# Keys innermost in a first layer's state, and another order of v and q units in a second layer

### What is the reference?

```python
# first layer: 16 heads of 8 channels, cumulative along the sequence
Q, K = relu(q), relu(k)
kv_state = jnp.einsum('blhd,blhm->blhdm', K, v)
kv_cumsum = jnp.cumsum(kv_state, axis=1)
k_cumsum = jnp.cumsum(K, axis=1)
numerator = jnp.einsum('blhd,blhdm->blhm', Q, kv_cumsum)
denominator = jnp.einsum('blhd,blhd->blh', Q, k_cumsum)[..., None]
out = numerator / (denominator + EPS)
...
# second layer: 64 heads of 64 channels, attention among the heads of each token
q = jax.nn.relu(q) * SCALE
k = jax.nn.relu(k)
kv = jnp.einsum('bsid,bsjd->bsdj', k, v)
out = jnp.einsum('bsid,bsdj->bsij', q, kv)
q_norm = jnp.einsum('bsid,bsd->bsi', q, k.sum(axis=2))
out = out / (q_norm[..., None] + EPS)
return out.reshape(b, s, h * h) @ Wo + bo
```

### Which lines change?

In layer 0 the last two axes of three tiles change places, and the operands of four operations follow. In layer 1 the q units stand between v units, ScalarE evacuates whole q units, the output product comes in two blocks of 32 heads, after v2 and after q3, and the copy of its result, the transpose back, the residual and a part of the next norm move to other units.

```diff
-        kv = sb("l0_kv", [P, 2, 2, H0, D0, V0])
-        cum = sb("l0_cum", [P, 2, H0, D0, V0])
-        prod = sb("l0_prod", [P, 2, H0, D0, V0])
+        kv = sb("l0_kv", [P, 2, 2, H0, V0, D0])
+        cum = sb("l0_cum", [P, 2, H0, V0, D0])
+        prod = sb("l0_prod", [P, 2, H0, V0, D0])
...
-            flat = "p h d m -> p (h d) m"
-            return (prod[:, t].rearrange(flat), cum[:, t].rearrange(flat), qk[:, par, t, 0:D].unsqueeze(2).to_broadcast([P, D, V0]))
+            q = qk[:, par, t, 0:D].rearrange("p (h d) -> p h d", d=D0)
+            return prod[:, t], cum[:, t], q.unsqueeze(2).to_broadcast([P, H0, V0, D0])
...
-                            kv[:, par, t], k.unsqueeze(3).to_broadcast([P, H0, D0, V0]),
-                            v1[:, par, t].unsqueeze(2).to_broadcast([P, H0, D0, V0]), ALU.mult))
+                            kv[:, par, t], k.unsqueeze(2).to_broadcast([P, H0, V0, D0]),
+                            v1[:, par, t].unsqueeze(3).to_broadcast([P, H0, V0, D0]), ALU.mult))
...
-                    sums_done.mark(dve.tensor_reduce(nd[:, t], prod[:, t].rearrange("p h d m -> p h m d"), AX.X, ALU.add))
+                    sums_done.mark(dve.tensor_reduce(nd[:, t], prod[:, t], AX.X, ALU.add))
...
-    WO_AFTER = (2, 3, 5, 6)
+    WO_AFTER = (("v", 2), ("q", 3))
...
-            seq += [("v", u) for u in range(UNITS)]
-            seq += [("q", u) for u in range(UNITS)]
+            seq += [("v", 0), ("v", 1), ("v", 2), ("v", 3), ("q", 0), ("v", 4), ("q", 1), ("v", 5), ("q", 2), ("q", 3), ("q", 4),
+                    ("v", 6), ("q", 5), ("q", 6), ("v", 7), ("q", 7)]
...
-    BY = {"act": ("att", "ks", "q"), "dve": ("att", "turn", "k0", "v", "k", "q"), "pe": EVERY}
+    BY = {"act": ("att", "ks", "q"), "dve": ("att", "turn", "k0", "v", "k"), "pe": EVERY}
...
-                        if par == 0:
-                            last = act.activation(qa[half(ab), :, heads_of(u, par), :].rearrange("p t c s -> p c t s"), ps,
-                                                  ACT.Relu, scale=SCALE)
+                        last = act.activation(qa[half(ab), :, heads_of(u, par), :].rearrange("p t c s -> p c t s"), ps,
+                                              ACT.Relu, scale=SCALE)
...
-                            if u == 0 and (not isinstance(g, int) or g >= 0):
+                            if u == 4 and (not isinstance(g, int) or g >= 0):
                                 copy_output(g)
...
-                            if (w, u) == ("q", 0):
+                            if (w, u) == ("v", 6):
                                 turn_back(g)
...
-                    after = None if isinstance(g, int) and g < 0 else ("q", 2) if has(g, 1) else places(g)[-1]
+                    after = None if isinstance(g, int) and g < 0 else ("v", 7) if has(g, 1) else places(g)[-1]
...
-                        if has(g, 3) and (w, u) == ("v", 6):
+                        if has(g, 3) and (w, u) == ("v", 5):
                             normalise(g + 3)
```

More of the change, by code:

```diff
@@ L496, in sums @@
                         cum_ps_done.wait(act, 6 * n + 3 * t + k + 1)
-                        cum_done.mark(act.copy(cum[:, t, heads].rearrange("p h d m -> p (h d m)"), cum_ps[:, k, 0:width]))
+                        cum_done.mark(act.copy(cum[:, t, heads].rearrange("p h m d -> p (h m d)"), cum_ps[:, k, 0:width]))
                 def attended(n):
@@ L572, in sums @@
                         pe.matmul(cum_ps[:, k, 0:width], upto_sb[:, :],
-                                  kv[:, par, t, heads].rearrange("p h d m -> p (h d m)"), start=True, stop=False)
+                                  kv[:, par, t, heads].rearrange("p h m d -> p (h m d)"), start=True, stop=False)
                         cum_ps_done.mark(pe.matmul(
                             cum_ps[:, k, 0:width], last_sb[:, :],
-                            cum[:, 1 - t, heads].rearrange("p h d m -> p (h d m)"), start=False, stop=True))
+                            cum[:, 1 - t, heads].rearrange("p h m d -> p (h m d)"), start=False, stop=True))
                 def attended(n):
@@ L1136, in attend @@
                         wait_evacuated(pe, "act", g - 1, at(g - 1, "q", UNITS - 1))
-                        wait_evacuated(pe, "dve", g - 1, at(g - 1, "q", UNITS - 1))
+                        wait_evacuated(pe, "dve", g - 1, at(g - 1, "v", UNITS - 1))
                         ks_col_done.wait(pe, g + 1)
@@ L1181, in body @@
                         if not isinstance(g, int) or g >= 0:
-                            if w == "v" and u in WO_AFTER:
-                                output(g, WO_AFTER.index(u))
+                            if (w, u) in WO_AFTER:
+                                output(g, WO_AFTER.index((w, u)))
                             if isinstance(g, int) and g == LAST and (w, u) == ("att", NB - 1):
@@ L1255, in values @@
                     evac["dve"].mark(last)
[L1257 to L1264, removed]
                 def attend(g, n, k):
@@ L1300, in body @@
                             values(g, n, u)
-                        elif w == "q":
-                            queries(g, n, u)
                         elif w in ("k", "k0"):
```

### What does the profiler show before the change?

The page is one execution under the profiler, slowest core; times in us unless marked ns, Lnnn a source line. Parts: engine busy times, 40 slices in busy tenths (PEclk is TensorE's granted clock), DMA queues, the critical chain, the costliest instruction groups (busy, mean ns, idle before and its releaser), DMA issues. The chain is left out here.

```text
span 3343.1 us, 92216 instructions
## 1 busy us (share of the span) xinstructions
PE 2846.0 (85%) x37618; PEld 2449.5 (73%) x37618; DVE 2808.3 (84%) x5724; ACT 1057.5 (32%) x2488; POOL 875.3 (26%) x920
## 2 busy tenths in 40 slices
PE   4767677369999999999999999999999985888876
PEld 2333333269998998999899899899989985788622
DVE  5999999778888888888888888888888873777599
ACT  2333333212233223223222322322322232555344
POOL 3555556302111111211111111121111121222166
PEclk8888878789999999999999999999999998989899
DMA  2000000210000000000000000000000002111133
GB/s 56 24 26 24 26 23 23 52 31 7 7 8 10 7 7 12 7 7 10 9 7 7 12 7 7 11 8 7 10 9 7 5 9 83 39 38 39 40 98 85
DMA packets 104354, 75.41 MB, mean 23 GB/s; under 512 B 8384, under 2 KB 101312, under 8 KB 103872
## 3 DMA queue, kind: packets, MB, share of 16 engines
q1 hardware_dynamic: 104000, 70.19, 7.4%
HBM read 48.21 MB, written 21.95 MB: 21 GB/s over the span
## 5 line engine op out<-in xcount | busy, mean ns | idle before, releaser
L1114 PE MATMUL l_ring<-l_hT_hi,l_w_hi 128*128 128x256 f32 x3072 | 905.4, 295 | 37.6 <-DVE l_qa L1262 21.6
L1115 PE MATMUL l_ring<-l_hT_lo,l_w_hi 128*128 128x256 f32 x3072 | 859.9, 280 | 0.0
L1116 PE MATMUL l_ring<-l_hT_hi,l_w_lo 128*128 128x256 f32 x3072 | 859.7, 280 | 0.0
L1254 DVE TENSOR_TENSOR l_v<-l_ring,l_ks 64x512 f32<-64x512 f32 x1024 | 706.1, 690 | 138.7 <-PE l_ring L1116 124.1
L1005 POOL TENSOR_TENSOR l_qa<-l_qa,l_rden 128x384 f32<-128x384 f32 (+1 forms) x320 | 279.2, 883 | 1373.4 <-ACT l_qa L1030 1308.8
L1114 PEld LDWEIGHTS l_ring<-l_hT_hi,l_w_hi 128*128 128x128 f32 x3072 | 578.5, 188 | 80.8 <-ACT l_qa L1036 27.0
L1115 PEld LDWEIGHTS l_ring<-l_hT_lo,l_w_hi 128*128 128x128 f32 x3072 | 580.0, 189 | 0.1
L1116 PEld LDWEIGHTS l_ring<-l_hT_hi,l_w_lo 128*128 128x128 f32 x3072 | 579.3, 189 | 0.0
L1159 PE MATMUL l_o_ps<-l_qa,l_wo 64*128 64x128 f32 x8192 | 492.9, 272 | 1.9 <-DVE l_qa L1277 1.9
L1159 PEld LDWEIGHTS l_o_ps<-l_qa,l_wo 64*128 64x128 f32 x8192 | 469.1, 186 | 18.6 <-issue 2.1
L1036 ACT ACTIVATE l_qa<-l_ring 64x512 f32<-64x512 f32 x512 | 321.0, 627 | 196.4 <-PE l_ring L1116 193.3
(11 more groups left out here) (214 smaller groups left out, 3653.6 us busy)
## 6 DMA issues: line engine op xcount, KB each, us to landing
l_staged<-L_wqkv SPq DMA_DIRECT2D x32, 192.0 KB, 2.4
l_x<-x SPq DMA_DIRECT2D x64, 64.0 KB
x<-l_y SPq DMA_DIRECT2D x64, 64.0 KB
l_h<-x SPq DMA_DIRECT2D x64, 64.0 KB
l_xres<-x SPq DMA_DIRECT2D x64, 64.0 KB
l_wo<-L_wo SPq DMA_DIRECT2D x2, 2048.0 KB, 17.5
x<-l_xres SPq DMA_DIRECT2D x64, 64.0 KB
fa_x<-x SPq DMA_DIRECT2D x64, 64.0 KB
```

Source lines behind the costliest of these rows:

```text
L1114: pe.matmul(ps[:, c], w_hi[:, cols], hi, start=True, stop=False)
L1115: pe.matmul(ps[:, c], w_hi[:, cols], lo, start=False, stop=False)
L1116: last = pe.matmul(ps[:, c], w_lo[:, cols], hi, start=False, stop=True)
L1254: last = dve.tensor_tensor(v[half(ab), :, heads_of(u, par), :].rearrange("p t c s -> p c t s"), ps, scale, ALU.mult)
```

### What were the times without the change?

| what | before |
|---|---|
| median of 3 runs | 3347.2 us (3344.03 to 3348.34) |
| profiled execution, its time | 3344.94 us |
| profiled execution, its span | 3343.1 us |
| TensorE busy | 2846.0 us, 85% |
| VectorE busy | 2808.3 us, 84% |
| ScalarE busy | 1057.5 us, 32% |
| GpSimd busy | 875.3 us, 26% |

### Faster or slower?

New time over old: 0.9862, so faster.

| what | before | after |
|---|---|---|
| median | 3345.61 us (4 runs, 3343.3 to 3348.34) | 3300.14 us (4 runs, 3298.09 to 3300.47) |
| ratio, 95% interval | | 0.9862, 0.9845 to 0.988 |
| span of the profiled execution | 3343.1 us | 3296.0 us |
| VectorE busy | 2808.3 us | 2421.7 us |
| ScalarE busy | 1057.5 us | 1374.3 us |

A forecast was written before the change was run, and what follows sets the result against it. The prediction took VectorE to set the pace in the first layer, and TensorE to wait for the evacuating engines in the second. 3347 - 48 (first layer) - 10 (second) = 3289 us; predicted 3288, range 3240 to 3328.

The forecast's parts named there:

- The cost of the stride: Layer 0, VectorE's two key sums per pair: keys innermost saves 0.84 us each, 54 us over 32 pairs, 48 counted.
- the prediction's strongest way to the other side: Layer 0 sums slow through GpSimd, no gain; layer 1's ScalarE tail costs 1 us in 31 rounds: 3378 us; slower 0.10.
- Product and outer product keep their sizes: Layer 0: these operations keep their sizes, and TensorE and ScalarE their work, beside the shorter sums; no separate time given.
- such waits: Layer 0: other VectorE operations are stretched, x's addition to 1770 ns; part of the 54 us may be lost, 48 counted.
- The second layer: Layer 1 rounds: q7 evacuated 41 to 42 us after v0, k7 reached earlier; 0 to 0.9 us a round, 10 us.

### Why was the prediction right in its range and its direction, and where its terms were off?

The main cause of the 45.5 us is the distance between the elements that VectorE's sum over the keys reads. Reading eight adjacent products instead of eight that stand nine apart, and nothing else, took the sum from 2195 to 1341 ns and made the kernel 48.2 us faster. Two smaller effects nearly cancel beside it: GpSimd's product, slower in the new layout, took some 13 to 17 us of this back, and the second layer's new order added some 20.

*The cost of the stride.* The prediction took the difference between the strided sum and a contiguous operation of the same size, 0.84 us, twice in each of 32 pairs, 54 us, and counted 48 us of it because of waits. The size was right (0.85 us), and so was the 48 us, for the sum alone. That the sum was slow because of GpSimd's concurrent work, the prediction's strongest way to the other side, is refuted: with the sum's order changed alone, and GpSimd multiplying as before, it took 1341 ns. In the trace before it took 2177 to 2229 ns wherever it lay, and after 1339 to 1346 ns. The Trainium skill, "SBUF — State Buffer", section "Door 1: The DMA port swizzle", says that accesses which leave a 16-byte line each time pay a penalty. The trace agrees in direction (36 bytes apart, 2195 ns; adjacent, 1341 ns); the page gives no size.

*"Product and outer product keep their sizes."* This is the step that failed. The sizes stayed, but the time of one did not: GpSimd's product of tile 1 went from 2177 to 2762 ns. Some 0.43 us of this come from the form of its operands: the queries changed from one value repeated nine times to a row of eight repeated nine times, and with the old form put back the product took 2332 ns. The other 0.15 us come with the shorter sum, for with the sum's order changed alone the product took 2348 ns. VectorE's product took 1351 ns in both forms. With the old form put back on GpSimd alone, the changed kernel took 3282.8 us, about 17 us less, 12.9 of them in the first layer. So the first layer's change alone brought 32.9 us, and 30.7 us in the trace of the whole change, where the prediction had 48.

*The way from there to the end* was named only as "such waits". In these traces VectorE's scaling of x and its addition to x, which read two tensors in SBUF, end just after the GpSimd operation that they met (the scaling at 307.54, GpSimd's outer product at 307.39 us; before, the addition at 318.28, GpSimd's product at 317.99). With shorter sums VectorE reaches the scaling of x while GpSimd's product still runs, and waits through that and the outer product behind it: 3.86 us for two operations that take 0.61 us undisturbed. So a change in these GpSimd operations reaches the pair in full. With its second outer product cut to one head in sixteen (1.86 us less), the scaling took 2.00 us, the pair 15.9 in place of 17.76 us, and the kernel 3237.3 us. The Trainium skill, "SBUF — State Buffer", section "Who interferes with whom", has this as a lock: a VectorE operation with two SBUF inputs and a GpSimd operation that reads SBUF block each other, whichever comes second waits, and a reduction never does. These traces agree: in the changed kernel the scaling is stretched (3.86 against 0.61 us), and so are the addition to x (2.44 against 0.58 us in two neighbouring pairs) and GpSimd's first outer product (3.19 against 2.21 us for the second), while the sum stays at 1339 to 1346 ns.

*The second layer*, forecast at 0 to 0.9 us a round and 10 us in all (the middle of that range would be 14), was right in mechanism and too small in size. ScalarE's last q unit ends 41.1 us after the round's first v unit (forecast 41 to 42), VectorE reaches the last k unit 0.6 us earlier, and the rounds together became 22.2 us shorter, 0.7 us each. The units ahead of the first round, which the prediction left out, took 2.6 us more, part of them at half the clock. Alone, this part brought 22.6 us. Moving q to ScalarE does not bring this by itself: with whole q units on ScalarE in the old order, with the four old output blocks, the kernel took 3566 us.

*The sum* came out at 3300.1 us against 3288 (its terms, 3347 less 48 and 10, give 3289): by the traces the forecast had 17 us too much in the first layer and about 10 too little in the second, and 3 us more went in a part that nobody touched. That it came within 12 us is in part luck, since the two errors point opposite ways.

### What carries over to other kernels?

When an operation on the bounding engine gets shorter, look in the timeline at what that engine meets next: here it came earlier to an operation that waits for GpSimd and gave part of the gain back, and the neighbour's durations became the term that counts. A layout change is priced for each engine that reads the layout, since the same form that costs one engine nothing (VectorE, 1351 ns) may cost another almost a fifth more (GpSimd, 2332 to 2762 ns). Work that two engines shared can be handed to the idler one alone when units of the other stand between its own. Here ScalarE took 627 ns a piece and VectorE 695, and still eight whole q units in a row on ScalarE kept TensorE waiting.

### What did the runs show of the hardware that was not expected?

- GpSimd's multiplication of 1152 elements took 2177 ns with the second operand constant over nine neighbours, and 2762 ns with rows of eight repeated. The view decides some 0.43 us of this (2332 ns with the old one put back on the changed kernel); up to 0.2 us of the new mean may be waits for VectorE, as the shortest was 2615 ns in the new form and 2167 ns in the old. The runs do not part the repeated row from the shorter rows (eight against nine) and the third axis that come with it.
- With eight whole q units in a row on ScalarE, TensorE was busy 4.50 and then 3.88 of 7 us, waiting for ScalarE, and its granted clock fell to a mean of 0.78 and 0.73 (0.50, the lower level of 1.2 GHz, for some 6 us) in the middle of a round. In a round of the changed kernel, where it was busy 61.15 of 64 us, it stayed at 1.00.
